# Three moves in VectorE's order of work in a fused transformer block: scalings of attention weights and the work beside them

### Which function is being tuned?

```python
# x: (16, 512, 128); _layernorm(x) goes in, and the result is added to x
q = jnp.einsum('bne,de->bnd', x, Wq)
k = jnp.einsum('bne,de->bnd', x, Wk)
v = jnp.einsum('bne,de->bnd', x, Wv)
logits = jnp.einsum('bnd,bmd->bnm', q, k)
score = jax.nn.softmax(logits, axis=-1) * (1 / sqrt(128))
att = jnp.einsum('bnm,bmv->bnv', score, v)
...
x = x + _L1_attn_ref(_layernorm(x, axis=-1), L1_attn_Wq, L1_attn_Wk, L1_attn_Wv)
x = x + 0.5 * _L1_ffn_ref(_layernorm(x, axis=-1), L1_ffn_w_gate, L1_ffn_w_up, L1_ffn_w_down)
```

### What was edited?

In VectorE's loop the four preparations and the scaling of the previous chunk trade places in two of a tile's four chunks. In chunk 0 the normed rows stand ahead of the scaling, in chunk 3 the keys' low part, the moments and their aggregation do. Chunks 1 and 2 keep their order. No instruction is added, removed or resized.

```diff
             for c in range(PIECES):
                 n, slot = t * PIECES + c, c % 2
                 largest(n, slot)
-                if c or not is_first(t):
-                    scale(n - 1, 1 - slot)
-                if c == 2 and not is_first(t):
-                    self.add(dve, t - 1)
                 if c == 0:
                     norm.norm_rows(dve, self.T + t + 1, 1 - parity)
-                elif c == 1:
-                    norm.cut_low(dve, self.T + t + 1, 1 - parity)
                 elif c == 3:
                     if not is_last(t):
                         cut_k(t + 1, 1 - parity)
                     norm.moments(dve, self.T + t + 2)
                     norm.aggregate(dve, self.T + t + 2)
+                if c or not is_first(t):
+                    scale(n - 1, 1 - slot)
+                if c == 2 and not is_first(t):
+                    self.add(dve, t - 1)
+                elif c == 1:
+                    norm.cut_low(dve, self.T + t + 1, 1 - parity)
```

### Where does the old version spend its time?

One profiled execution on the slowest core, in us unless ns is written; L12 is line 12 of the kernel. 1 busy time (PEld: TensorE's weight loads), 2 busy tenths in 40 slices (PEclk: granted clock), 3 DMA queues, 4 the chain that ended last, 5 costly groups with the idle time before them and its releaser, 6 DMA issues. The chain is left out here.

```text
span 2970.6 us, 81140 instructions
## 1 busy us (share of the span) xinstructions
PE 2724.3 (92%) x27312; PEld 2192.8 (74%) x27312; DVE 2444.5 (82%) x4163; ACT 1843.7 (62%) x3279; POOL 2167.7 (73%) x1452
## 2 busy tenths in 40 slices
PE   5999999996699999999999997799999999999998
PEld 3777777775577777777777776577777777777776
DVE  5777777779899999999999997577777777777776
ACT  4666666666466666656666664566666666666665
POOL 2666666667799999999999998466666666741156
PEclk9999999999899999999999999799999999999999
DMA  3000000006111111111111110100000000000000
GB/s 119 8 8 7 7 7 7 7 22 149 49 39 40 38 36 38 34 36 37 35 42 41 39 38 10 36 15 15 14 14 14 7 0 1 0 1 0 0 22 36
DMA packets 91331, 79.33 MB, mean 27 GB/s; under 512 B 63456, under 2 KB 72032, under 8 KB 90720
## 3 DMA queue, kind: packets, MB, share of 16 engines
q1 hardware_dynamic: 89552, 75.55, 9.4%
q10 hardware_dynamic: 1552, 0.42, 0.1%
HBM read 50.76 MB, written 25.17 MB: 26 GB/s over the span
## 5 line engine op out<-in xcount | busy, mean ns | idle before, releaser
L1647 POOL TENSOR_TENSOR heads_e<-heads_e,heads_inverse 128x2048 f32<-128x2048 f32 x256 | 1049.4, 4110 | 27.4 <-ACT heads_inverse L1611 21.6
L1621 ACT ACTIVATE heads_e<-heads_score 128x1024 f32<-128x1024 f32 x512 | 520.8, 1017 | 367.2 <-PE heads_score L1501 366.8
L1569 DVE TENSOR_REDUCE heads_top<-heads_score 128x64 fp32r<-128x1024 f32 x512 | 607.3, 1241 | 8.7 <-PE heads_score L1491 8.7
L1576 DVE TENSOR_REDUCE heads_partial<-heads_e 128x128 f32<-128x1792 f32 x256 | 521.4, 2037 | 0.3 <-ACT heads_e L1621 0.3
L776 POOL TENSOR_TENSOR late_h_low<-late_h,late_h_high 128x512 fp32r<-128x512 f32 x256 | 330.2, 1292 | 212.7 <-ACT late_h_high L677 212.7
L776 POOL TENSOR_TENSOR early_h_low<-early_h,early_h_high 128x512 fp32r<-128x512 f32 x256 | 330.7, 1292 | 209.6 <-ACT early_h_high L677 209.4
L1501 PE MATMUL heads_score<-heads_top,heads_minus 128*128 128x512 f32 x1024 | 372.0, 445 | 79.3 <-DVE heads_top L1569 75.6
L1491 PEld LDWEIGHTS heads_score<-heads_queries,heads_keys 128*128 128x128 bf16 x8192 | 255.5, 98 | 90.6 <-issue 67.5
L1491 PE MATMUL heads_score<-heads_queries,heads_keys 128*128 128x64 bf16 x8192 | 285.9, 194 | 19.5 <-DMA heads_queries<-thirds_q 19.5
L1514 PE MATMUL heads_heads<-heads_e,heads_values 128*32 128x128 f32 x8192 | 289.3, 280 | 7.6 <-POOL heads_e L1647 6.2
L847 DVE TENSOR_TENSOR late_up<-late_up,late_share 128x512 f32<-128x512 f32 x256 | 178.8, 699 | 107.7 <-PE late_up L275 98.5
(11 more groups left out here) (281 smaller groups left out, 6412.6 us busy)
## 6 DMA issues: line engine op xcount, KB each, us to landing
heads_keys<-thirds_k SPq DMA_DIRECT2D x512, 32.0 KB
heads_queries<-thirds_q SPq DMA_DIRECT2D x512, 32.0 KB
thirds_q<-early_heads_thirdsq SPq DMA_DIRECT2D x48, 128.0 KB, 2.3
thirds_k<-early_heads_thirdsk SPq DMA_DIRECT2D x48, 128.0 KB, 2.3
xT<-in_xT SPq DMA_DIRECT2D x16, 256.0 KB, 2.7
x_kept<-xT SPq DMA_DIRECT2D x16, 256.0 KB, 2.0
heads_kept<-heads_heads_out SPq DMA_DIRECT2D x256, 16.0 KB
late_heads_in<-heads_kept SPq DMA_DIRECT2D x16, 256.0 KB, 2.7
```

What stands on the lines that cost most here:

```text
L1569: nc.vector.tensor_reduce(top[half][:, :], score[slot][:, :].rearrange("p (b q) -> p q b", b=BATCH), AX.X, ALU.max).then_inc(top_done, 1)
L1576: nc.vector.tensor_reduce(partial[slot % 2][:, :], e[slot][:, 0:COUPLES, :, :].rearrange("p a q t -> p q a t"), AX.XY, ALU.add).then_inc(s ...
L1621: nc.scalar.activation(e[c][:, :, half * HALF:(half + 1) * HALF, :], score[slot][:, :].rearrange("p (a t q) -> p a q t", a=BATCH // 2, t=2 ...
L1647: nc.gpsimd.tensor_tensor(e[piece][:, :, :, :], e[piece][:, :, :, :], inverse[piece % 2][:, :].unsqueeze(1).unsqueeze(3).broadcast_to([P, ...
```

### What were the times without the change?

| | before |
|---|---|
| median of 3 runs | 2971.77 us (2970.39 to 2975.18) |
| profiled execution, its own time | 2972.75 us |
| span of the profile | 2970.6 us |
| PE (TensorE) busy | 2724.3 us, 92% |
| DVE (VectorE) busy | 2444.5 us, 82% |
| ACT (ScalarE) busy | 1843.7 us, 62% |
| POOL (GpSimd) busy | 2167.7 us, 73% |
| maxima of this stage, line 1772 | 64, started from 2633.5 to 2836.1 us |
| granted TensorE clock, mean | 0.985 of full speed |

### What did the forecast say?

No engine was full; a loop of waits through VectorE was taken to bound the stage. A cost of 0.59 less a gain of 0.54 gave 0.05 us per tile, about 0.8 over 16 tiles: 2972.8 us, range 2967.5 to 2978.5.

### Did it help?

The edit hardly moved the run time (+0.2%).

| | before | after |
|---|---|---|
| median of 22 runs each | 2970.69 us (2967.08 to 2975.18) | 2976.96 us (2971.65 to 2981.25) |
| ratio, 95% interval | | 1.002 [1.0014, 1.0026] |
| profiled execution, its own time | 2972.75 us | 2978.48 us |
| span of the profile | 2970.6 us | 2976.3 us |
| first to last maximum of the stage (line 1772) | 202.6 us | 207.5 us |

The kernel is slower by 0.2%, about 6.3 us between the medians. Of the 5.7 us between the spans, 4.9 lie in the stage of the change and 1.3 behind it; what came ahead of it ended 0.5 us sooner. VectorE became less busy while the kernel became slower.

A forecast was written before the change was run, and what follows sets the result against it.

The forecast's parts named there:

- forecast of no change: Whole kernel: about 0.8 us more over 16 tiles, practically nothing, so 2972.8 us.
- The mechanism: VectorE's loop of waits in the stage: work leaves one place and about as much arrives at another, 0.05 us later per tile.
- the rival named as the way to slower: TensorE turns the rows back about 0.5 us later; if 0.4 is not absorbed, 6.4 us over 16 tiles; slower had chance 0.2.
- within 0.2%: Outcome for the whole kernel: time stays within 0.2% of before; chance 0.6.
- slower: Outcome for the whole kernel: slower than the band of 0.2%; chance 0.2.
- First term: VectorE, keys' low part: starts without waiting behind a scaling, so low part, moments, deviation and rows come 0.54 us sooner.
- Second term: VectorE, between the rows and the next maximum: a scaling with its reciprocal, hidden before, now costs 0.59 us per tile.
- 0.1 us of room: TensorE's projection, once the low part is waited for: about 0.1 us to absorb the later turning back of the rows.

### Why the forecast of no change was nearly, but not quite, right

**Main cause.** In each tile ScalarE makes the keys' high part, VectorE subtracts it to get their low part and takes the moments of a tile ahead, GpSimd makes the deviation from these, and VectorE makes the normed rows and then the next row maximum, for which ScalarE waits. The kernel takes 1.002 [1.0014, 1.0026] times as long as before because a scaling that had been hidden in VectorE's wait for GpSimd now stands openly between the normed rows and the next row maximum, at 0.68 us per tile, and the earlier start of the keys' low part pays back only 0.35 us of it. A tile of the stage went from 13.07 to 13.40 us, and the stage, from its first to its last maximum, from 202.6 to 207.5 us: 4.9 of the 5.7 us between the two profiles. Another 1.3 us came behind the stage, told below, and what lies ahead of it ended 0.5 us sooner. Both halves were seen alone: with only the rows moved ahead of the scaling a tile took 13.67 us and the kernel 2984.18 us, ratio 1.0049 [1.0034, 1.0063]; with only the keys' low part and the moments moved ahead a tile took 12.92 and 13.13 us in turn, and the ratio was 1.0001 [0.9992, 1.0009].

**The mechanism was right.** The prediction held that the change takes work off one place of a loop through VectorE and puts about as much onto another, and summed 0.59 us lost less 0.54 us gained to 0.05 us per tile, 0.8 us in all. The places and the signs were right, but the difference of the two terms was 0.33 us, not 0.05. That the time lies in the stated range, 2967.5 to 2978.5 us, is owed in part to its width: 2976.96 us are 4.2 above the forecast of 2972.8 and 1.0 below the 2978 of the rival named as the way to slower, and a ratio of 1.002 stands on the edge between the outcomes "within 0.2%" and "slower". (With the 2971.77 us known then, 0.8 us more make 2972.6, not 2972.8.)

**First term mis-sized: the gain, 0.54 us.** The keys' low part did start 0.10 us after ScalarE's high part, as forecast. But it then took 0.88 us instead of 0.68: moved forward, it overlaps GpSimd's subtraction for the queries, which in the kernel before had hit the scaling ahead of it (1.15 us there, 0.49 in all 64 scalings now). The collision with GpSimd did not go away, it went over from one operation to the next, at 0.20 us instead of 0.66. From ScalarE's high part to the rows are 3.83 us where they were 4.18: a gain of 0.35. With the other half of GpSimd's subtraction left out of the changed kernel, it ended before the low part began, the low part took 0.69 us and a tile 13.22 us, so this overlap costs 0.18 us per tile. The Trainium skill, on the page "SBUF — State Buffer", section "Who interferes with whom", says that a VectorE instruction with two SBUF inputs contends with a GpSimd instruction that reads SBUF. The trace agrees: 0.88 us with the overlap, 0.69 without. The prediction priced the scaling's escape from GpSimd and forgot to ask who would then meet it.

**Second term mis-sized: the cost, 0.59 us.** It was read off the scaling behind a tile's second maximum. The one that became exposed stands behind the first maximum and scales the fourth chunk of the tile before: from its reciprocal's start to the next maximum's it takes 0.68 us (2754.26 to 2754.94), since 0.28 instead of 0.19 us pass from the reciprocal's start to the scaling's. That gap was there before too, hidden in the wait for GpSimd; VectorE in the kernel before:

```profile
2750.33 0.15 DVE L1778 RECIPROCAL late_seq_inverse<-late_seq_total 128x1 f32<-128x1 f32 x1
2750.61 0.49 DVE L1782 TENSOR_SCALAR late_h<-late_gated,late_seq_inverse 128x512 f32<-128x512 f32 x1
```

**The named way to slower gave almost the right time, for the wrong reason.** It put the kernel at 2978 us if TensorE, which turns the fourth chunk's weights ahead of turning the rows back, could not absorb the delay of the turning. TensorE did turn the rows back 2.66 us after their start on VectorE instead of 1.42, which is 1.24 us later and more than the 0.5 forecast, but from the maximum behind the rows to the next high part of the keys the changed kernel takes 7.61 us and the one before 7.60: all absorbed. The prediction saw 0.1 us of room there. But the late turning still ended at 2756.24, 0.58 us before ScalarE, which was busy with earlier work, came to copy the rows (2756.82). With TensorE turning the rows back first, their turning came 1.24 us sooner and the tile stayed at 13.40 us, the kernel at 1.0015 [1.0005, 1.0024] of before.

**A term that was not in the sum.** Behind the stage the changed kernel loses another 1.3 us: from the last maximum to the first addition of the dense half that follows are 21.63 us instead of 20.31. There TensorE ran on the lower granted clock for a few microseconds (told in the last section).

### What carries over to other kernels?

A wait of one engine for another is a place where work can cost nothing, as the scaling of 0.68 us did here; before an operation is moved out of such a place, ask what it costs in the open, and what then fills the wait. And when an operation is brought forward, look at what the engine that slows it when both run at once, here GpSimd, does at its new time: the collision can go over to the operation that takes the old one's place.

### What did the runs show of the hardware?

Behind the stage ScalarE loads a table (1.28 us) and TensorE idles for 2.27 us, in the kernel before as in the changed one. TensorE's first work behind the gap, before and after:

```profile
2845.20 0.63 PE L320 MATMUL late_bank<-ident,late_xs 128*128 128x128 f32 x4 [2.27 <-issue]
```

```profile
2849.60 0.75 PE L320 MATMUL late_bank<-ident,late_xs 128*128 128x128 f32 x4 [2.27 <-issue]
```

Up to there the two are level: it starts 9.12 and 9.14 us behind the last maximum (2836.08 and 2840.46). What follows differs. These are windows of the two kernels at the same distance from the last maximum; the columns are the window and its length, then busy us of PE, PEld, DVE, ACT and POOL with their instructions, TensorE's granted clock, DMA share and GB/s. Before:

```profile
2842.10:2845.10 3.00, 0.84 (x8) 0.65 (x6) 0.48 (x1) 2.97 (x5) 0.00 (x0) 1.00 0.00 0
2845.10:2848.10 3.00, 2.90 (x20) 2.65 (x21) 2.37 (x11) 2.76 (x7) 1.38 (x2) 1.00 0.00 0
2848.10:2851.10 3.00, 3.00 (x16) 2.36 (x15) 3.00 (x8) 1.88 (x4) 2.92 (x4) 1.00 0.03 8
```

After:

```profile
2846.50:2849.50 3.00, 0.83 (x8) 0.64 (x6) 0.49 (x1) 2.97 (x5) 0.00 (x0) 1.00 0.00 0
2849.50:2852.50 3.00, 2.90 (x12) 2.65 (x13) 2.21 (x11) 2.09 (x4) 1.38 (x2) 0.58 0.00 0
2852.50:2855.50 3.00, 3.00 (x16) 2.59 (x16) 2.29 (x5) 1.35 (x3) 2.73 (x3) 0.85 0.03 8
```

With nearly the same idle stretch the clock fell to its lower level (0.58 of full speed over the next 3 us, so mostly 1.2 GHz) in the changed kernel and not in the one before, and TensorE got through 12 matmuls instead of 20 there. The table gives every kernel of this case; the clock is that of the second such window, and the second column says how often per tile TensorE waits for scaled weights where it did not before.

| kernel | waits for weights per tile | last maximum to first addition | clock behind the gap |
|---|---|---|---|
| before | none | 20.31 us | 1.00 |
| low part and moments alone | one | 20.33 us | 1.00 |
| rows alone | one, longer | 21.65 us | 0.57 |
| changed | two | 21.63 us | 0.58 |
| changed, shorter subtraction | two | 21.51 us | 0.50 |
| changed, TensorE's order turned | one | 21.62 us | 0.56 |

All four kernels with the rows ahead of the scaling lose the clock, the two without keep it, each in one profiled execution. The stage ahead of the gap gives TensorE more idle time in the changed kernel than before (181.66 us busy of 207.5 against 184.17 of 202.6). But with TensorE's order turned it was busy for 187.73 us of 207.5, nearly the share of the kernel before, and the clock fell all the same. No run here isolated what decides it, so the cause stays open. The kernels that lose the clock take 1.2 to 1.3 us longer from the last maximum to the first addition than those that keep it.
